# A transformer layer with experts on eight cores: the attention's run-in in another order, with more idle matmuls

## The chip, the cores and the metric

The kernel runs as one program on the eight cores of one Trainium2 chip, two dies of four cores. Each core works for itself, without exchange with the others. The metric is device time in microseconds (us) of the slowest core. In the text PE is the matmul engine (TensorE), DVE the vector engine, ACT the scalar engine, POOL GpSimd and SP the engine that issues most DMAs; "granted clock" is the share of 2.4 GHz that PE is given, 1.00 or 0.50.

## The reference

The input is 4 sequences of 2048 tokens with 256 features. The layer norms and the routed experts (16 of them, 4 per token, and a shared one) follow the attention and are left out here.

```python
def mha(xin, wq, bq, wk, bk, wv, bv, wo, bo):      # 8 heads of 16
    q, k, v = (xin @ w.T + b for w, b in ((wq, bq), (wk, bk), (wv, bv)))
    scores = einsum('bshd,bthd->bhst', q, k) / sqrt(DK)
    a = softmax(scores, axis=-1)
    return einsum('bhst,bthd->bshd', a, v).reshape(b, s, DH) @ wo.T + bo

def holt(x, alpha, beta):                          # level and trend, along the sequence
    def step(carry, xt):
        level, trend = carry
        nl = alpha * xt + (1 - alpha) * (level + trend)
        nt = beta * (nl - level) + (1 - beta) * trend
        return (nl, nt), nl
    ...

x1 = layernorm(xh + mha(xh, ...first weights), g1, be1)        # xh: first 128 features
xsh = holt(x, 0.1, 0.1)[:, :, :128]
x2 = layernorm(xsh + mha(xsh, ...second weights), g2, be2)
y = concatenate([x1, x2], axis=-1)
x = layernorm(x + layernorm(y + relu(y @ w_ff1.T + b1) @ w_ff2.T + b2))
x = layernorm(x + experts(x))
```

## The kernel before

Two cores share a sequence. Each computes keys and values of all 2048 tokens and queries of its own 1024. A *unit* is one head, one chunk of 512 queries and one of the two branches (plain, smoothed): 32 units, each with 16 score matmuls of 128 keys by 512 queries (`score`, L356), the exponential on ACT (L590) and the weighted sum of values (`weigh`, L373).

Scores want the row's maximum subtracted, so a first pass finds it: `max_scores` (L339) makes 128 queries by 512 keys, 16 matmuls to a unit, two at a time into one of two bank pairs (`p_pair`), and DVE reduces each pair of 1024 columns to one (`take_max`, L613). The 16 maxima of a unit are joined by `split_max`, turned and loaded into the last row of the queries by SP (`load_rows`). This pass runs `LEAD` = 31 matmuls ahead of the scores; the 31 that stand ahead of the first score are the *run-in*.

For precision keys and queries are split into a high and a low part, stacked as rows by DMAs: the rows 0 to 63 of `k_rows` and `q_rows` serve the first 1024 keys (half 0), the rows 64 to 127 the other 1024 (half 1). SP stacks keys (`stack_keys`, three DMAs for each half), POOL queries (`stack_queries`, six, half 1 first). One semaphore for each head counts the keys of both halves and one the queries; `wait_stacked` waits for all of them. `half_of(m)` = (m + 32) % 2 sets the half of matmul m, so that the two of a pair take different halves of the rows.

What stands ahead: `WARM_UPS` matmuls on zeros, six projections (chunks) of 512 tokens in the order `QK_ORDER` (keys of half 1, queries, keys of half 0), each taken by ACT (high part, L578) and then by DVE (low part, L661), which frees the bank (`parts_ready`); then 16 matmuls for values, which DVE takes in two steps (L632). `attention_plan` writes the order of the run-in as a list that PE, ACT and DVE each walk in order:

- `states` and `join_states`: the states of the smoothing at 16 block ends, from DMA-loaded blocks (`holt_loaded`); the sum stands ahead of the first maximum, the joining behind the first pair;
- `level_states` and `levels` (four each): the smoothed tokens of one chunk, taken by ACT (L546);
- `keep_busy`: a matmul of 128 columns on the features whose result nobody reads, from the third pair on behind every pair.

Which two bank pairs are used follows from the place in the order (`dve_at`, `act_at`).

Of the kernel before, what the change touches and what calls it, by code (L numbers as in the profile page):

```python
# [4 lines left out]
F32 = mybir.dt.float32  # L5
# [8 lines left out]
DH = D // 2  # L14
KC = D // 128
H, DK = 8, 16
T = 128
# [29 lines left out]
STACK = HALVES * len(Q_PART)  # L47
# [3 lines left out]
LEVELS_FIRST, LEVELS_STRIDE = QUAD, 8  # L51
WARM_UPS = 2
# [18 lines left out]
def half_of(m):  # L71

    return (m + LEAD + 1) % HALVES


def attention_plan():
# [14 lines left out]
    for i in range(NT // V_TILES):  # L91
        dve_at["v", 0, i * V_TILES] = len(dve_at)
        at[6 + 3 * i, 12] = ("v", 1, i * V_TILES)
# [11 lines left out]
    run_in.append(("states",))  # L105
    made = 0
    for m in range(LEAD):
        if m == HALVES:
            run_in.append(("join_states",))
        if m % LEVELS_STRIDE == LEVELS_FIRST and len(act_at) < NCH:  # L110
            act_at["levels", len(act_at)] = len(act_at)
            run_in.append(("level_states", len(act_at) - 1))
        block(m, run_in)
        if m % HALVES and m > LEVELS_FIRST:
            run_in.append(("keep_busy",))
        if made < len(act_at) and ((m + 1 - LEVELS_FIRST) % LEVELS_STRIDE == LEVELS_STRIDE // 2 or m == LEAD - 1):
            run_in.append(("levels", made))
            made += 1
# [14 lines left out]
def attention(nc, a, shared, handed, early):  # L133
# [11 lines left out]
    with ExitStack() as ctx:  # L145
# [39 lines left out]
            sem("qk_made"), sem("hi_made"), sem("parts_ready"), [sem(f"stacked{h}") for h in range(H)])  # L185
        first_queries, later_queries = ([sem(f"{k}_queries{h}") for h in range(H)] for k in ("first", "later"))
# [15 lines left out]
        def stack_keys(queue, h, half):  # L202

            for j, part in enumerate(K_PART):
                queue.dma_start(ks[SIDE * half + j:SIDE * (half + 1):ROW_STEP, h, :].bitcast(F32),
                                k_part[part][h:DH:H, half * KEYS:(half + 1) * KEYS].bitcast(F32)).then_inc(stacked[h], 16)
# [10 lines left out]
        def stack_queries(queue, h, done):  # L217

            for half in (1, 0):
                for j, part in enumerate(Q_PART):  # L220
                    queue.dma_start(qs[SIDE * half + j:SIDE * (half + 1):ROW_STEP, h, :].bitcast(F32),  # L221
                                    q_part[part][h:DH:H, :].bitcast(F32)).then_inc(done, 16)

        def wait_stacked(engine, h, branches):

            engine.wait_ge(stacked[h], 16 * STACK * branches)
            engine.wait_ge(first_queries[h], 16 * STACK)
            if branches == 2:
                engine.wait_ge(later_queries[h], 16 * STACK)
# [64 lines left out]
        def _(pe):  # L294
# [13 lines left out]

            def project_qk(bank, branch, i):
# [16 lines left out]
            def max_scores(m):  # L326

                branch, c, h = unit_of(m // MAX_JOBS)
                j = m % MAX_JOBS
                half, t, kc = half_of(m), j // 2 % TC, j // 2 // TC  # L330
                side = m % 2
                if j == 0 and c == 0:
# [1460 lines left out]
```

## Time and profile before

| | |
|---|---|
| time, median of 3 runs | 667.43 us (663.12 to 713.86) |
| time of the profiled execution | 666.08 us |
| span of its slowest core, core 0 | 664.3 us |
| spans of the eight cores | 650.2 to 664.3 us |
| PE busy on core 0 | 610.4 us (92%) |
| DVE, ACT, POOL busy | 493.1, 384.2, 168.5 us |

The span is the time from a core's first to its last instruction; the profiled execution's time is that of the slowest core with start and end around it. Busy shares are over the whole span, and stages differ.

### The profile page before, as it was taken

The numbers are of one execution on the slowest core, as the hardware profiler recorded it, in microseconds if no ns is written. First come the engines' busy times: TensorE is split into PE (matmuls) and PEld (weight loads), VectorE is DVE, ScalarE is ACT, GpSimd is POOL, SyncE is SP. The second block draws the span as 40 slices with busy tenths as digits, with TensorE's granted clock in tenths as the row PEclk, the third lists the DMA queues.
The fourth block names the chain that finished last, engine by engine and source line by source line (L and its number), as shares of the span: only waits on it lengthen the run. The fifth ranks groups of instructions, "written<-read, shape, count | busy, mean of one in ns | idle before, by whom it ended". The sixth has DMA issues, their size and how long they took to land. (4 is left out here: it accounts for less than half of the span.)

```text
span 664.3 us, 10051 instructions; the slowest of 8 cores (650.2 to 664.3 us)
## 1 busy us (share of the span) xinstructions
PE 610.4 (92%) x3634; PEld 335.4 (50%) x3634; DVE 493.1 (74%) x665; ACT 384.2 (58%) x727; POOL 168.5 (25%) x208
## 2 busy tenths in 40 slices
PE   8997999999989999999999998899897898999994
PEld 4452333333323333333333332488776786888883
DVE  5568888877888988988978885368876869554444
ACT  3017887777777877878868878577531242222221
POOL 4994101121394430000000001222003523333220
PEclk9689999999999999999999999999897999999998
DMA  7545110000243321100000000291013122334321
GB/s 200 149 126 129 41 35 0 1 2 1 48 130 98 109 64 42 26 1 0 1 2 1 1 1 1 70 325 66 1 14 99 42 56 54 59 65 94 64 34 33
DMA packets 39753, 38.01 MB, mean 57 GB/s; under 512 B 24198, under 2 KB 28312, under 8 KB 39672
## 3 DMA queue, kind: packets, MB, share of 16 engines
q1 hardware_dynamic: 35544, 28.17, 18.2%
q0 software_dynamic: 4016, 9.19, 4.8%
q8 instruction: 30, 0.49, 0.3%
q14 instruction: 19, 0.16, 0.1%
q10 hardware_dynamic: 144, 0.00, 0.0%
HBM read 23.51 MB, written 1.11 MB: 37 GB/s over the span
## 5 line engine op out<-in xcount | busy, mean ns | idle before, releaser
L613 DVE TENSOR_REDUCE max_part<-p_pair 128x1 f32<-128x1024 f32 x256 | 305.4, 1221 | 57.9 <-PE p_pair L339 56.5
L590 ACT ACTIVATE prob<-p_score 128x512 f32<-128x512 f32 x512 | 270.8, 603 | 77.3 <-PE p_score L356 77.3
L339 PE MATMUL p_pair<-k_rows,q_rows 63*128 63x512 f32 x512 | 198.2, 467 | 18.4 <-ACT prob L590 5.2
L356 PE MATMUL p_score<-q_rows,k_rows 64*128 64x512 f32 x512 | 199.8, 464 | 2.8 <-ACT prob L590 2.8
L339 PEld LDWEIGHTS p_pair<-k_rows,q_rows 63*128 63x128 f32 x512 | 83.3, 187 | 192.1 <-ACT prob L590 143.1
L373 PE MATMUL p_av<-prob,v_ones 128*32 128x512 f32 x1024 | 136.4, 604 | 2.4 <-ACT prob L590 0.7
L356 PEld LDWEIGHTS p_score<-q_rows,k_rows 64*128 64x128 f32 x512 | 82.5, 184 | 12.8 <-ACT prob L590 12.5
L1387 DVE TENSOR_TENSOR act_lo<-gated,act_hi 128x512 fp32r<-128x512 f32 x52 | 48.3, 928 | 47.8 <-ACT act_hi L1276 47.6
L1291 ACT ACTIVATE gated<-p_unit 128x512 f32<-128x512 f32 x36 | 21.6, 599 | 106.2 <-PE p_unit L1086 83.8
L1668 POOL TENSOR_TENSOR gated<-gated,cw_all 128x512 f32<-128x512 f32 x32 | 43.9, 1376 | 112.6 <-ACT gated L1291 70.3
L1084 PE MATMUL p_unit<-h_feat,w_experts_high 128*128 128x512 f32 x144 | 58.2, 404 | 7.0 <-DVE gated L1379 7.0
L1085 PE MATMUL p_unit<-h_feat,w_experts_high 128*128 128x512 f32 x144 | 57.8, 401 | 0.0
L1086 PE MATMUL p_unit<-h_feat,w_experts_low 128*128 128x512 f32 x144 | 57.8, 401 | 0.0
L221 POOL DMA_DIRECT2D q_rows<-y_feat x96 | 46.0, 486 | 32.4 <-PE p_score L356 21.3
L1084 PE MATMUL p_acc<-w_experts_high,act_hi 128*128 128x256 f32 x144 | 41.5, 288 | 5.2 <-DVE act_lo L1387 5.1
L1276 ACT ACTIVATE act_hi<-gated 128x512 fp32r<-128x512 f32 x52 | 32.7, 628 | 22.9 <-DVE gated L1379 15.0
L830 POOL TENSOR_TENSOR z_scale<-z_var_eps,z_power 128x8 f32<-128x8 f32 x1 | 1.7, 1667 | 159.6 <-DVE z_var_eps L682 159.6
L1086 PE MATMUL p_acc<-w_experts_high,act_lo 128*128 128x256 f32 x144 | 40.6, 282 | 0.0
L1085 PE MATMUL p_acc<-w_experts_low,act_hi 128*128 128x256 f32 x144 | 40.5, 281 | 0.0
L373 PEld LDWEIGHTS p_av<-prob,v_ones 128*32 128x32 f32 x1024 | 20.8, 108 | 35.6 <-issue 19.5
L1379 DVE TENSOR_TENSOR gated<-p_unit,gated 128x512 f32<-128x512 f32 x36 | 24.6, 682 | 16.9 <-POOL gated L1668 16.8
L1084 PEld LDWEIGHTS p_unit<-h_feat,w_experts_high 128*128 128x128 f32 x144 | 27.6, 192 | 12.6 <-DVE gated L1379 7.7
(193 smaller groups left out, 704.2 us busy)
## 6 DMA issues: line engine op xcount, KB each, us to landing
cw_all<-cw_kept SPq DMA_DIRECT2D x32, 256.0 KB, 4.8
w_raw<-in_experts SPq DMA_DIRECT2D x17, 384.0 KB, 13.2
k_rows<-k_part SPq DMA_DIRECT2D x96, 64.0 KB, 2.1
q_rows<-y_feat POOLq DMA_DIRECT2D x96, 64.0 KB, 2.6
q_rows<-max_neg SPq DMA_DIRECT2D x128, 0.5 KB, 2.0
ff_raw<-in_ff POOLq DMA_DIRECT2D x8, 256.0 KB, 4.1
x_feat<-in_x_feat SPq DMA_DIRECT2D x4, 256.0 KB, 5.7
x_in<-in_x_own SPq DMA_DIRECT2D x2, 512.0 KB, 7.2
```

The costliest lines, as they stand in the source:

```text
L221: queue.dma_start(qs[SIDE * half + j:SIDE * (half + 1):ROW_STEP, h, :].bitcast(F32), q_part[part][h:DH:H, :].bitcast(F32)).then_inc(done, 16)
L339: done = nc.tensor.matmul(banks[:, side, :], qs[row:row + MAX_ROW, h, q0:q0 + T], ks[row:row + MAX_ROW, h, kc * C:(kc + 1) * C], start=Tru ...
L356: nc.tensor.matmul(bank[:, :], ks[row:row + SIDE, h, key:key + T], qs[row:row + SIDE, h, c * C:(c + 1) * C], start=True, stop=True).then_i ...
L373: last = nc.tensor.matmul(p_av[32 * j:32 * j + 2 * DK, :], va[branch][:, col:col + 2 * DK], prob[quad % 2][:, j, :], start=(quad == 0), st ...
L590: nc.scalar.activation(prob[k // QUAD % 2][:, k % QUAD, :], bank[:, :], ACT.Exp, scale=1.0 / DK ** 0.5).then_inc(act_read, 1)
L613: nc.vector.reduce_max(mpart[n % 2][:, t, kc:kc + 1], pair, AX.X).then_inc(dve_read, 1)
L1084: nc.tensor.matmul(dst, lhs[0], rhs[0], start=start, stop=False)
L1085: nc.tensor.matmul(dst, lhs[0], rhs[1], start=False, stop=False)
L1086: return nc.tensor.matmul(dst, lhs[1], rhs[0], start=False, stop=stop)
L1276: nc.scalar.activation(act_hi[side][:, :], gated[side][:, :], ACT.Copy).then_inc(high_made, 1)
L1387: nc.vector.tensor_tensor(act_lo[side][:, :], gated[side][:, :], act_hi[side][:, :].bitcast(F32), ALU.subtract).then_inc(operand, 1)
L1668: nc.gpsimd.tensor_tensor(gated[side][:, :], gated[side][:, :], cwb[:, n % CW_BUFS, :], ALU.mult).then_inc(weighted, 1)
```

## The change

It rewrites the run-in and what stands ahead of it, and leaves the rest of the program as it is.

- The first unit's 16 maxima go by key halves: the first four pairs read half 1 alone, the next four half 0 (`max_of`). A pair now holds the two key chunks of one half. From the second unit on the halves alternate as before.
- Semaphores for stacked keys and queries are split by half; the first pair waits for half 1, the fifth for half 0.
- The values go into the run-in list, the state sums from ahead of the first pair to behind it, the joining behind the third pair. The level pieces go one by one behind pairs, two of three, from the fifth pair on.
- Idle matmuls have 256 columns (`IDLE`): one between two chunks, in the run-in one behind the second and the fourth pair and then behind every third. `WARM_UPS` is 3.

```diff
-STACK = HALVES * len(Q_PART)
+STACK = len(Q_PART)
-LEVELS_FIRST, LEVELS_STRIDE = QUAD, 8
-WARM_UPS = 2
+LEVELS_FIRST, LEVELS_STRIDE = QUAD, 3
+IDLE = 256
+WARM_UPS = 3
...
-def half_of(m):
-
-    return (m + LEAD + 1) % HALVES
+def max_of(m):
+
+    j = m % MAX_JOBS
+    if m < MAX_JOBS:
+        half = 1 - j // HALF_TILES
+        return half, j % HALF_TILES // 2, j % 2, half
+    return (m + LEAD + 1) % HALVES, j // 2 % TC, j // 2 // TC, j // 2 // TC
...
-    run_in.append(("states",))
-    made = 0
+    for i in range(NT // V_TILES):
+        values(i)
+    pieces = 0
     for m in range(LEAD):
-        if m == HALVES:
-            run_in.append(("join_states",))
-        if m % LEVELS_STRIDE == LEVELS_FIRST and len(act_at) < NCH:
-            act_at["levels", len(act_at)] = len(act_at)
-            run_in.append(("level_states", len(act_at) - 1))
         block(m, run_in)
-        if m % HALVES and m > LEVELS_FIRST:
-            run_in.append(("keep_busy",))
-        if made < len(act_at) and ((m + 1 - LEVELS_FIRST) % LEVELS_STRIDE == LEVELS_STRIDE // 2 or m == LEAD - 1):
-            run_in.append(("levels", made))
-            made += 1
+        pair = m // HALVES
+        if m % HALVES == 0:
+            continue
+        if pair in (0, 2):
+            run_in.append(("join_states",) if pair else ("states",))
+        elif pair < LEVELS_FIRST:
+            run_in.append(("keep_busy", False))
+        elif (pair - LEVELS_FIRST) % LEVELS_STRIDE == 2 or pieces == 2 * NCH:
+            run_in.append(("keep_busy", True))
+        else:
+            i = pieces // 2
+            if pieces % 2 == 0:
+                act_at["levels", i] = len(act_at)
+            run_in.append(("levels" if pieces % 2 else "level_states", i))
+            pieces += 1
...
-        def wait_stacked(engine, h, branches):
+        def wait_stacked(engine, h, branches, half):
 
-            engine.wait_ge(stacked[h], 16 * STACK * branches)
-            engine.wait_ge(first_queries[h], 16 * STACK)
+            engine.wait_ge(stacked[half][h], 16 * STACK * branches)
+            engine.wait_ge(first_queries[half][h], 16 * STACK)
...
+            def idle(bank, src, columns):
+
+                nc.tensor.matmul(bank[:, 0:columns], src[:, 0:T], src[:, 0:columns], start=True, stop=True)
+
...
-                if j == 0 and c == 0:
-
-                    wait_stacked(pe, h, branch + 1)
+                if m < MAX_JOBS:
+                    if m % HALF_TILES == 0:
+
+                        wait_stacked(pe, h, 1, half)
+                elif m % MAX_JOBS == 0 and c == 0:
+
+                    for i in range(HALVES):
+                        wait_stacked(pe, h, branch + 1, i)
...
-            def keep_busy():
-
-                nc.tensor.matmul(p_av[:, 2 * DH:3 * DH], xT[:, 0:T], xT[:, 0:DH], start=True, stop=True)
+            def keep_busy(states_read):
+
+                if not states_read:
+
+                    pe.wait_ge(parts_ready, QK_CHUNKS)
+                idle(p_av if states_read else p_act[SCORES - 1], xT, IDLE)
...
                 project_qk(p_act[i % SCORES], 0, i).then_inc(qk_made, 1)
-            for t0 in range(0, NT, V_TILES):
-                project_v(0, t0)
-
-            pe.wait_ge(parts_ready, QK_CHUNKS)
+                if i < QK_CHUNKS - 1:
+                    idle(p_av, xT[:, c * C:(c + 1) * C], IDLE)
```

PE's order from the values to the first level piece, before. The values are the matmuls that write `p_pair` from `w_qkv`, the pairs of maxima those that write it from `k_rows`; the state sums read `holt_first` and `x_half`, the joining `state_parts`, the idle matmuls `x_feat`, the level pieces `holt_state` and `holt_lin`.

```order
L321 MATMUL p_pair<-w_qkv,x_feat 128x128 x16
L425 MATMUL p_av<-holt_first,holt_carry 32x128
L428 MATMUL p_av<-x_half,holt_lout 32x128 x16
L339 MATMUL p_pair<-k_rows,q_rows 128x512 x2
L436 MATMUL p_av<-state_parts,quad_sum 32x128
L339 MATMUL p_pair<-k_rows,q_rows 128x512 x2
L449 MATMUL p_score<-holt_state,holt_states 128x512
L339 MATMUL p_pair<-k_rows,q_rows 128x512 x2
L441 MATMUL p_av<-x_feat 128x128
L339 MATMUL p_pair<-k_rows,q_rows 128x512 x2
L441 MATMUL p_av<-x_feat 128x128
L456 MATMUL p_score<-holt_lin,x_half 128x128 x4
```

The sums stand right behind the values, and the first level piece behind the second pair.

The same stretch of PE now, up to the first level piece.

```order
L340 MATMUL p_pair<-w_qkv,x_feat 128x128 x16
L362 MATMUL p_pair<-k_rows,q_rows 128x512 x2
L448 MATMUL p_av<-holt_first,holt_carry 32x128
L451 MATMUL p_av<-x_half,holt_lout 32x128 x16
L362 MATMUL p_pair<-k_rows,q_rows 128x512 x2
L326 MATMUL p_score<-x_feat 128x256
L362 MATMUL p_pair<-k_rows,q_rows 128x512 x2
L459 MATMUL p_av<-state_parts,quad_sum 32x128
L362 MATMUL p_pair<-k_rows,q_rows 128x512 x2
L326 MATMUL p_score<-x_feat 128x256
L362 MATMUL p_pair<-k_rows,q_rows 128x512 x2
L477 MATMUL p_score<-holt_state,holt_states 128x512
```

A pair stands right behind the values, four pairs and two idle matmuls ahead of the first level piece.

PE's order in the warm-ups and the chunks, now; before, the two warm-ups and the six chunks (L315) followed each other without anything between.

```order
L326 MATMUL p_av<-prob 128x512 x3
L334 MATMUL p_score<-x_feat,w_by_dim 128x512
L326 MATMUL p_av<-x_feat 128x256
L334 MATMUL p_score<-x_feat,w_by_dim 128x512
L326 MATMUL p_av<-x_feat 128x256
L334 MATMUL p_score<-x_feat,w_by_dim 128x512
```

Behind each chunk but the last stands an idle matmul on that chunk's features. The orders of DVE, ACT, POOL and SP are the same as before.

## Rows read from the trace of the kernel before

**Rows 1.** Cores of the profiled run: span and mean granted TensorE clock.

```profile
core 0: 664.3 us, clock 0.976
...
core 3: 656.5 us, clock 0.982
```

**Rows 2.** Score matmul on cores 0 and 3: durations, first and last start.

```profile
L356 PE MATMUL p_score<-q_rows,k_rows x16: 386/491/501, 48.6 to 59.3; 64*128 64x512 f32 x16
...
L356 PE MATMUL p_score<-q_rows,k_rows x27: 387/496/502, 41.2 to 59.8; 64*128 64x512 f32 x27
```

**Rows 3.** Stretches of core 0: busy by engine, granted clock, DMA.

```profile
core 0: us, PE busy (x) PEld busy (x) DVE busy (x) ACT busy (x) POOL busy (x), PEclk, DMA share, GB/s
17.10:20.40 3.30, 1.69 (x37) 1.06 (x36) 1.29 (x2) 0.28 (x1) 3.01 (x7) 1.00 0.75 216
20.40:37.90 17.50, 17.45 (x49) 9.63 (x50) 9.96 (x9) 0.86 (x2) 16.16 (x28) 0.51 0.39 117
37.90:48.50 10.60, 10.60 (x52) 6.11 (x50) 8.29 (x7) 1.20 (x2) 9.82 (x18) 1.00 0.44 123
```

**Rows 4.** The same of core 1, core 2 and core 7.

```profile
24.00:28.00 4.00, 4.00 (x16) 2.90 (x16) 2.45 (x2) 0.00 (x0) 3.65 (x7) 0.50 0.40 113
...
19.70:40.40 20.70, 20.64 (x99) 11.79 (x99) 17.79 (x16) 2.06 (x4) 19.36 (x34) 1.00 0.50 142
...
24.60:28.00 3.40, 3.40 (x15) 2.72 (x14) 2.04 (x2) 0.19 (x1) 3.40 (x7) 0.51 0.66 199
```

**Rows 5.** Timeline of core 0: start, length, what, idle time before.

```profile
15.72 1.29 DVE L632 TENSOR_TENSOR v_ones<-p_pair,b_v 128x512 f32<-128x512 f32 x2 [0.37 <-PE p_pair L321]
...
17.45 1.29 DVE L632 TENSOR_TENSOR v_ones<-p_pair,b_v 128x512 f32<-128x512 f32 x2 [0.44 <-PE p_pair L321]
...
17.87 0.37 PE L425 MATMUL p_av<-holt_first,holt_carry 2*32 2x128 f32 x2 [0.46 <-DMA holt_state<-in_holt_state]
...
18.18 1.08 PE L428 MATMUL p_av<-x_half,holt_lout 128*32 128x128 f32 x32
...
20.45 0.50 PE L339 MATMUL p_pair<-k_rows,q_rows 63*128 63x512 f32 x2 [1.19 <-DMA k_rows<-k_part]
...
21.00 2.52 DVE L613 TENSOR_REDUCE max_part<-p_pair 128x1 f32<-128x1024 f32 x2 [2.26 <-PE p_pair L339]
```

**Rows 6.** Timeline of core 2, PE, at the upper level.

```profile
19.76 0.50 PE L339 MATMUL p_pair<-k_rows,q_rows 63*128 63x512 f32 x2 [0.74 <-DMA k_rows<-k_part]
...
22.00 0.50 PE L339 MATMUL p_pair<-k_rows,q_rows 63*128 63x512 f32 x2
22.43 0.49 PE L441 MATMUL p_av<-x_feat 128*128 128x128 f32 x2
22.85 0.50 PE L339 MATMUL p_pair<-k_rows,q_rows 63*128 63x512 f32 x2
...
40.41 0.74 PE L356 MATMUL p_score<-q_rows,k_rows 64*128 64x512 f32 x2
```

**Rows 7.** Queries' DMAs: issues (core 0); all: KB, median us to landing.

```profile
14.04 3.10 POOL L221 DMA_DIRECT2D q_rows<-y_feat  x6 [8.87 <-DVE y_feat L661]
...
q_rows<-y_feat POOLq DMA_DIRECT2D x96, 64.0 KB, 2.6
```

**Rows 8.** Timeline of core 0, PE, in the experts' stage.

```profile
561.31 0.39 PE L1085 MATMUL p_unit<-h_feat,w_experts_high 128*128 128x512 f32 x1
561.54 0.40 PE L1086 MATMUL p_unit<-h_feat,w_experts_low 128*128 128x512 f32 x1
```

**Rows 9.** Timeline of core 0: warm-ups, first chunk, a later chunk's passes.

```profile
1.32 3.78 PE L481 MATMUL p_av<-prob 128*128 128x512 f32 x4 [1.32 <-POOL prob L769]
6.00 1.19 PE L315 MATMUL p_score<-x_feat,w_by_dim 128*128 128x512 f32 x1 [0.90 <-DMA x_feat<-in_x_feat]
...
10.93 0.19 PEld L315 LDWEIGHTS p_score<-x_feat,w_by_dim 128*128 128x128 f32 x1 [0.24 <-issue]
11.37 0.19 PEld L315 LDWEIGHTS p_score<-x_feat,w_by_dim 128*128 128x128 f32 x1 [0.26 <-issue]
```

**Rows 10.** Timeline of core 0, PE, at the lower level.

```profile
24.17 0.79 PE L339 MATMUL p_pair<-k_rows,q_rows 63*128 63x512 f32 x2
...
24.89 0.79 PE L441 MATMUL p_av<-x_feat 128*128 128x128 f32 x2
```

More of the change, by code:

```diff
@@ L184, in attention @@
         qk_made, hi_made, parts_ready, stacked = (
-            sem("qk_made"), sem("hi_made"), sem("parts_ready"), [sem(f"stacked{h}") for h in range(H)])
-        first_queries, later_queries = ([sem(f"{k}_queries{h}") for h in range(H)] for k in ("first", "later"))
+            sem("qk_made"), sem("hi_made"), sem("parts_ready"), [[sem(f"stacked{i}_{h}") for h in range(H)] for i in range(HALVES)])
+        first_queries, later_queries = (
+            [[sem(f"{k}_queries{i}_{h}") for h in range(H)] for i in range(HALVES)] for k in ("first", "later"))
         states_summed, parts_taken, states_joined, states_set = (
@@ L205, in stack_keys @@
                 queue.dma_start(ks[SIDE * half + j:SIDE * (half + 1):ROW_STEP, h, :].bitcast(F32),
-                                k_part[part][h:DH:H, half * KEYS:(half + 1) * KEYS].bitcast(F32)).then_inc(stacked[h], 16)
+                                k_part[part][h:DH:H, half * KEYS:(half + 1) * KEYS].bitcast(F32)).then_inc(stacked[half][h], 16)
         def turn_weights(branch):
@@ L472, in _ @@
             jobs = {"max": max_scores, "o_sum": sum_quads, "o_tok": outputs_to_tokens,
[L473 to L474 removed]
+                    "o_feat": outputs_to_features, "project": project_out, "v": project_v, "y_turn": turn_first, "level_states": level_of_states, "levels": levels, "turn": levels_to_tokens, "states": sum_states, "join_states": join_states, "keep_busy": keep_busy,
                     "qk": lambda branch, i: project_qk(act_bank(("qk", branch, i)), branch, i).then_inc(act_full, 1)}
@@ L480, in _ @@
             for i in range(WARM_UPS):
-                nc.tensor.matmul(p_av[:, :], prob[0][:, 0, 0:T], prob[0][:, 0, :], start=True, stop=True)
+                idle(p_av, prob[0][:, 0, :], C)
             pe.wait_ge(w_loaded, 16)
@@ L609, in take_max @@
                     return
-                n, j = m // MAX_JOBS, m % MAX_JOBS
-                t, kc = j // 2 % TC, j // 2 // TC
+                n = m // MAX_JOBS
+                _, t, _, col = max_of(m)
                 pair = full(("max", m // 2))[:, :, :].rearrange("p a c -> p (a c)")
-                nc.vector.reduce_max(mpart[n % 2][:, t, kc:kc + 1], pair, AX.X).then_inc(dve_read, 1)
+                nc.vector.reduce_max(mpart[n % 2][:, t, col:col + 1], pair, AX.X).then_inc(dve_read, 1)
             def split_max(n):
@@ L698, in take_first @@
                 for i in range(2):
-                    wait_stacked(dve, H - 1, BRANCHES)
+                    for half in range(HALVES):
+                        wait_stacked(dve, H - 1, BRANCHES, half)
                     nc.vector.tensor_copy(yT[0][:, i, :], banks[:, i, :]).then_inc(norm_step, 1)
@@ L722, in _ @@
             dve.wait_ge(bv_loaded, 16)
-            for t0 in range(0, NT, V_TILES):
-                take_v(0, t0)
             for job in RUN_IN:
@@ L750, in split @@
                     for h in range(H):
-                        wait_stacked(pool, h, 1)
+                        for half in range(HALVES):
+                            wait_stacked(pool, h, 1, half)
                 pool.wait_ge(act_read, ACT_AT["qk", 1, i] + 1)
```

18 lines of the change are left out of this document (9 added, 9 removed).

## The prediction

> **What bounds the kernel now.** I read the cores view first. The time is that of the slowest core, and core 0 ends at 664.3 us while core 3 needs 656.5 [rows 1]; the run that was profiled took 666.08 us, so 1.8 us lie outside the span. The next question is where core 0 loses its time, and the row of the score matmul answers it: its first score starts at 48.6 us, that of core 3 at 41.2 [rows 2]. From there to the end core 0 takes 664.3 - 48.6 = 615.7 us and core 3 takes 656.5 - 41.2 = 615.3. The difference between the cores thus arises before the first score, in the run-in, which the change rewrites; the long part behind it is equal within 0.4 us.
>
> Inside the run-in the stretches of core 0 show the cause [rows 3]: from 20.4 to 37.9 us the granted clock is 0.51, so the lower of the two levels (1.2 GHz), although PE is busy 17.45 of 17.50 us; in the stretch ahead of it the clock is 1.00 (2.4 GHz). Core 1 stands at 0.50 in the same place, and core 7 has a short fall, at 0.51 from 24.6 to 28.0 us [rows 4]. What PE did just before it fell: 1.69 us of work in 3.30 us [rows 3]. The timeline says why: the state sums run from 18.18 for 1.08 us, and then PE sits idle 1.19 us until the stacked keys land and the first pair of maxima starts at 20.45 [rows 5].
>
> What the fall costs: core 0 takes 48.6 - 20.45 = 28.1 us from the first pair to the first score [rows 2, 5], and core 2, at the upper level throughout [rows 4], takes 40.41 - 19.76 = 20.6 [rows 6]. That is 7.5 us for 17.5 us at the lower level, 0.43 us for each. At the upper level the run-in is PE's: pair, idle matmul, pair follow each other at 22.00, 22.43, 22.85 without a gap.
>
> **The change, part by part.** *First maxima by key halves.* The first pair now needs only half 1 of keys and queries, three DMAs of each instead of six. On core 0 the queries' six issues stand from 14.04 over 3.10 us, so the third is out at about 15.6, and landing takes 2.6 us in the median [rows 7]: 18.2. The keys of half 1 wait for two chunks only and are issued ahead of that. The bank needs the first group of values taken, 15.72 + 1.29 = 17.0 [rows 5]. So the first pair starts at 18.2 instead of 20.45; the bounds are 17.6 (a faster landing) and 19.7 (the projections late, below).
>
> The price is on PE. Until now the two matmuls of a pair took rows 0 to 62 and rows 64 to 126, and ran at once: both stand in one record of 0.50 us, and the pair takes 0.43 from its start to the next [rows 6]. Now both read the same half of the rows, for the 8 pairs of the first unit. No pair of this kind is in the trace. The bounds are 0 (they overlap all the same) and another 0.43 each (as if each were a pair); I take 0.23, the step between two 512-column matmuls that follow each other through the whole array, 561.31 to 561.54 [rows 8]. 8 x 0.23 = 1.8 us, between 0 and 3.4. The Trainium skill, "TensorE: Matmul & The Clock Gate", Part 3 (Packing small matmuls), says that matmuls run concurrently when they lie in distinct row groups, which speaks against putting a pair into one. The 0.50 us for two agrees with it; by the row the term is 1.8 us, without the rule it would be 0.
>
> *State sums between pairs.* They leave the stretch ahead of the first pair, where the wait for DMAs covered them, and go behind it: 0.3 + 1.08, so 1.4 us more on PE [rows 5]. The joining only moves one pair later.
>
> *Idle matmuls.* Thirteen of 128 columns go (the order has them one by one), at 22.43 to 22.85 = 0.42 us each [rows 6]: -5.5 us. Five of 256 columns come; I estimate the wider one at 0.63, half again, since its weight load stays as it is, and at most 0.84: +3.2 us (to 4.2). The pieces of the levels are the same eight, at other places.
>
> From first pair to first score at the upper level: 20.6 - 5.5 + 3.2 + 1.4 + 1.8 = 21.5 us (19.7 to 24.0). DVE needs 15 maxima at some 1.2 us (2.52 for two [rows 5]), 18.4 us, and stays inside. It has to take the second values first, until 18.74 [rows 5]; PE's four early pairs with what lies between them fill 4 x 0.66 + 1.4 + 0.3 + 2 x 0.63 = 5.6 us, DVE's four maxima 4.9, so DVE delays none of the later pairs by more than some tenths.
>
> *Third warm-up and idle matmuls between chunks.* Two warm-ups end at 5.10, and PE then waits 0.90 us for the features [rows 9]. The third adds half of 3.78, less that wait: about 1 us on the first chunk. The chunk's two passes step by 0.44 us at the upper level (10.93 to 11.37, rows 9), so five idle matmuls of half a chunk add 5 x 0.44 = 2.2 us of PE time, twice that at the lower level. What hides it: the fourth chunk, on which the queries' DMAs wait, is held by the features' landing and by ACT and DVE in turn. If that cover fails, values end 1.5 us later and the first pair starts at 19.7 instead of 18.2. I take none of it on the path, and 0 to 1.5 for the range. SP's and POOL's queues keep their order; the more numerous semaphores are only read.
>
> *Clock.* I take it that it stays up. Before, the stretch from the values' end to the first pair held 1.69 us of work in 3.30; now from 18.2 to about 24 PE has 5.6 us in under 6. What is against it stands with the rivals.
>
> Sum for core 0: first score at 18.2 + 21.5 = 39.7 instead of 48.6, so 8.9 us earlier. Core 0 then ends at 39.7 + 615.7 = 655.4, core 3 at 655.0 by the same run-in. Time: 666.08 - 8.9 = **657.2 us**. The median shown, 667.43, is 1.35 above the profiled run; against it the gain is 1.5%. On a core that never fell the gain is only 40.4 - 39.7 [rows 6], under 1 us: the whole effect is that of the cores which fell.
>
> **The rivals.** *The clock falls in the new run-in too, for as long.* For it: the first pairs do little per microsecond in a shared half of the rows, and a clock that fell stayed low on core 0 with PE busy all the time [rows 3]. One core of eight is enough, since the slowest counts. Price 17.5 x 0.43 = 7.5 us: 664.7 us.
>
> *It falls and comes back soon.* As on core 7, 3.4 us at the lower level [rows 4]: 3.4 x 0.43 = 1.5 us, 658.7. The Trainium skill, same page, Part 1 (The HAM clock gate), says that activity releases the throttle; by that a busy PE would get its clock back at once. Core 7 agrees; core 0 does not, busy and low for 17.5 us, so a busy PE alone does not decide.
>
> *Slower than before.* A fall just behind the values that lasts to the first score: a pair takes 24.17 to 24.89 = 0.72 us at the lower level [rows 10] against 0.43, a factor of 1.67. From 21 us on, 18.7 us of the run become 31.3, and the first score comes at 52.3 instead of 48.6: 669.8 us. It decides from 8.9 / 0.43 = 20.7 us at the lower level on a core with a long rest. Against it: the longest stretch seen is 17.5 us.
>
> *The change does not bring the first pair forward.* Projections late (19.7) and dear pairs (24.0): first score at 43.7, 661.2 us.
>
> **How the numbers follow.** Forecast 0.45; long fall 0.25; short fall 0.15; late projections 0.08; slower 0.07. The range goes down to 653.5, which the lower bound of the run (1.8 less) and the scatter of runs of before (663.12 to 667.43) reach, and up to 666, which takes in the long fall and its scatter; the fall to the end is left out. About 2% is what a measurement of this kernel can tell from no change; 2% under 667.43 is 654.1, reached only at the end of the range: faster 0.09. Slower by over 2% would need 680.8, above every case: 0.02. Within 2%: 0.89.
>
> **What would show it.** The first pair at about 18 us with no wait for keys of half 0; first scores near 40 us on all cores and a granted clock of 1.00 in 20 to 40 us; pairs of the first unit at about 0.66 us, later ones at 0.43; from first score to end some 610 to 616 us as now. I am wrong if a core shows 0.50 for many microseconds in that stretch, or if the part behind the first score grows.

## The result, and the profile after

The changed kernel takes 683.49 us (median of 4 runs, 682.37 to 685.88), the kernel before on the same chip 665.97 (median of 4). The ratio is 1.0303 with a 95% interval of 1.0217 to 1.0388: 3% slower. The forecast was 657.2 us in a range of 653.5 to 666.0, so both the sign and the size are wrong. (Ratios here leave out executions in which the clock disturbed some of the cores, and are blank where too few are left; medians hold them all.)

The cores view of the profiled execution, 684.40 us, answers to [rows 1]. Now all eight cores end between 672.1 and 682.6 us; before, five of them needed less than 657.

```profile
core 0: 678.4 us, clock 0.929
...
core 3: 672.1 us, clock 0.940
core 4: 682.6 us, clock 0.922
```

The score matmuls divide the span, as [rows 2] did. First and last start of all 512, on the slowest core of after and then on that of before:

```profile
L379 PE MATMUL p_score<-q_rows,k_rows x512: 387/492/793, 54.9 to 438.3; 64*128 64x512 f32 x171
```

```profile
L356 PE MATMUL p_score<-q_rows,k_rows x512: 386/492/503, 48.6 to 421.3; 64*128 64x512 f32 x171
```

The first score comes at 54.9 us instead of 48.6 (6.3 later). From the first to the last score it takes 383.4 us instead of 372.7 (10.7 more). Behind the last score 244.3 stand against 243.0 (1.3 more). The three add up to the 18.3 us between 684.40 and 666.08. So the loss has two places, and the larger one lies where the change altered no instruction.

The page of core 4 has the granted clock in 40 slices of 17 us; in the slices of 0.8 up to the tenth lies what is new:

```profile
PEclk9656888888999999999999999899988989999998
```

Its stretches say what happened there. Columns are as in [rows 3]; the granted clock stands behind the POOL column.

```profile
10.00:26.00 16.00, 16.00 (x95) 10.55 (x94) 10.23 (x13) 3.29 (x6) 11.41 (x21) 0.83 0.74 212
26.00:60.00 34.00, 33.76 (x91) 16.51 (x89) 18.55 (x18) 6.13 (x11) 29.75 (x48) 0.51 0.48 134
60.00:174.00 114.00, 107.94 (x608) 38.99 (x600) 83.44 (x82) 77.88 (x150) 9.91 (x9) 0.81 0.07 15
174.00:400.00 226.00, 214.38 (x1362) 75.62 (x1360) 194.48 (x191) 178.12 (x345) 46.47 (x76) 1.00 0.15 39
```

Core 0 of before in the third of these stretches:

```profile
60.00:174.00 114.00, 106.28 (x664) 39.63 (x664) 92.75 (x92) 86.23 (x165) 11.81 (x11) 1.00 0.07 15
```

Two things are read from them. First, **a third clock level, 0.81**, beside the 1.00 and 0.50 of the profile of before: in 114 us PE is as busy as before and gets through 608 matmuls instead of 664. The clock record of the trace has it on all eight cores, from 10.3 to 13.3 us up to 173.2 to 174.4. Second, **a fall to 0.50 inside the run-in**, 34 us long on core 4 (26.6 to 60.7) where that of core 0 before was 17.5 [rows 3]. With it the first score comes at 49.1 to 54.9 us on the eight cores.

At the lower level the run-in is PE's. The timeline of core 4 shows two pairs there, each with what follows:

```profile
28.27 1.22 PE L362 MATMUL p_pair<-k_rows,q_rows 63*128 63x512 f32 x2
29.42 2.07 PE L484 MATMUL p_score<-holt_lin,x_half 128*128 128x128 f32 x8
...
31.43 1.22 PE L362 MATMUL p_pair<-k_rows,q_rows 63*128 63x512 f32 x2
32.58 1.22 PE L326 MATMUL p_av<-x_feat 128*128 128x256 f32 x2
```

A pair of one half takes 28.27 to 29.42 = 1.15 us, against 0.72 for a pair of both halves at the same level [rows 10].

### The profile page after: what moved, and what is told of

It reads as the page before. It is cut to its first block and busy times, and to the rows that moved or that the text cites. A ratio compares the mean times of both kernels' runs of the same rounds, so it can differ in the third digit from the quotient of the medians.

```text
span 682.6 us, 10078 instructions; the slowest of 8 cores (672.1 to 682.6 us)
## 1 busy us (share of the span) xinstructions
PE 637.7 (93%) x3630; PEld 346.4 (51%) x3630; DVE 497.1 (73%) x665; ACT 384.0 (56%) x727; POOL 169.2 (25%) x208
## 5 line engine op out<-in xcount | busy, mean ns | idle before, releaser
L362 PE MATMUL p_pair<-k_rows,q_rows 63*128 63x512 f32 x512 | 206.3, 484 | 12.9 <-ACT prob L615 6.5
L379 PE MATMUL p_score<-q_rows,k_rows 64*128 64x512 f32 x512 | 204.1, 477 | 2.8 <-ACT prob L615 2.8
L362 PEld LDWEIGHTS p_pair<-k_rows,q_rows 63*128 63x128 f32 x512 | 88.5, 197 | 197.1 <-ACT prob L615 149.4
L396 PE MATMUL p_av<-prob,v_ones 128*32 128x512 f32 x1024 | 144.5, 637 | 2.3 <-ACT prob L615 0.7
L379 PEld LDWEIGHTS p_score<-q_rows,k_rows 64*128 64x128 f32 x512 | 86.2, 192 | 12.8 <-ACT prob L615 12.5
L1412 DVE TENSOR_TENSOR act_lo<-gated,act_hi 128x512 fp32r<-128x512 f32 x52 | 51.4, 989 | 48.6 <-ACT act_hi L1301 48.4
```

The source lines that it names most:

```text
L362: done = nc.tensor.matmul(banks[:, side, :], qs[row:row + MAX_ROW, h, q0:q0 + T], ks[row:row + MAX_ROW, h, kc * C:(kc + 1) * C], start=Tru ...
L379: nc.tensor.matmul(bank[:, :], ks[row:row + SIDE, h, key:key + T], qs[row:row + SIDE, h, c * C:(c + 1) * C], start=True, stop=True).then_i ...
L396: last = nc.tensor.matmul(p_av[32 * j:32 * j + 2 * DK, :], va[branch][:, col:col + 2 * DK], prob[quad % 2][:, j, :], start=(quad == 0), st ...
L1412: nc.vector.tensor_tensor(act_lo[side][:, :], gated[side][:, :], act_hi[side][:, :].bitcast(F32), ALU.subtract).then_inc(operand, 1)
```

## Experiments

Three theories stood for 0.81: the idle matmuls between chunks bring it (A), the third warm-up does (B), or the new run-in does (C); within A, that what they read counts (A1) or only how densely they come (A2). For the falls to 0.50: one key half per pair (H), or the order and the idle matmuls around the pairs (O), and of these the pairs without an idle matmul behind them (G) or the wait and the state sums around the first pair (W). Other letters are explained where the expectations use them; no run has the number e13.

One execution shows one draw of the clock, so the runs are read over all their executions. The cores come in neighbouring pairs (0 and 1, 2 and 3, ...) that are at 0.81 together.

- "At 0.81" counts the pairs whose two mean clocks are both under 0.948 (the profile of after has 0.922 to 0.940). Where both means are 0.92 or more, they fit the 160 us at 0.81 of that profile; a lower mean stands for more time at a low clock. Of the first kind are all 14 pairs of the changed kernel, 13 of the 15 of e5 and 10 of the 24 of before; the pairs counted in e1, e6, e12 and e14 to e17 are all of the second.
- "Long fall" counts the cores of the other pairs with a mean clock under 0.970. That is a stand-in for the length of the fall, which only profiles show: of the 20 such cores in the profiles 17 have 27 us or more at 0.50 in the run-in and three 13.7 to 23.9, and four cores just above 0.970 have 27 to 31.
- The runs stand on several chips; each ratio is to the kernel before in the same session.

| kernel | median us | ratio to before, 95% | at 0.81 | long fall |
|---|---|---|---|---|
| before, 88 executions | 663.8 to 668.8 | | 24 of 352 | 51 of 656 |
| changed | 683.5 | 1.0303 (1.0217 to 1.0388) | 14 of 16 | 1 of 4 |
| e1 no chunk idles | 672.7 | | 2 of 16 | 19 of 28 |
| e2 chunk idles alone | 660.5 | 0.9992 (0.9944 to 1.0039) | 1 of 40 | 1 of 78 |
| e3 all idles on zeros | 669.7 | 1.0147 (1.0003 to 1.0291) | 0 of 16 | 13 of 32 |
| e4 third warm-up alone | 678.1 | | 3 of 16 | 1 of 26 |
| e5 start, old run-in | 683.9 | 1.0285 (1.0245 to 1.0325) | 15 of 16 | 0 of 2 |
| e6 new run-in alone | 672.2 | 1.0110 (1.0058 to 1.0163) | 2 of 16 | 9 of 28 |
| e7 e6, both halves | 671.6 | 1.0103 (1.0054 to 1.0151) | 1 of 16 | 12 of 30 |
| e8 e3, wider idles | 671.4 | | 2 of 16 | 5 of 28 |
| e9 e5, chunk idles on zeros | 658.0 | 0.9875 (0.9768 to 0.9982) | 4 of 16 | 0 of 24 |
| e10 e2, wider zero idles | 663.5 | 0.9939 (0.9885 to 0.9993) | 3 of 40 | 0 of 74 |
| e11 e9, wider zero idles | 660.4 | 0.9954 (0.9906 to 1.0003) | 0 of 40 | 0 of 80 |
| e12 one half, old order | 673.0 | 1.0105 (1.0039 to 1.0170) | 2 of 40 | 36 of 76 |
| e14 e7, sums first | 666.5 | 1.0030 (0.9979 to 1.0081) | 2 of 40 | 18 of 76 |
| e15 e7, idle after every pair | 667.1 | 0.9998 (0.9952 to 1.0044) | 6 of 40 | 0 of 68 |
| e16 e14, start on zeros | 664.4 | 0.9970 (0.9915 to 1.0025) | 2 of 40 | 7 of 76 |
| e17 all mended | 662.5 | 0.9946 (0.9911 to 0.9982) | 4 of 44 | 0 of 80 |
| e18 e9 again | 659.3 | 0.9901 (0.9870 to 0.9933) | 0 of 32 | 1 of 64 |

### What brings 0.81

**e1, the idle matmuls between chunks taken out of the changed kernel.**

```diff
-                if i < QK_CHUNKS - 1:
-                    idle(p_av, xT[:, c * C:(c + 1) * C], IDLE)
```

> The changed kernel without the five idle matmuls between chunks; third warm-up and the whole new run-in stay. Theory A (the idle matmuls between chunks bring the granted clock of 0.81 that all eight cores show from 10 to 174 us): no stretch at 0.81, the scores from the first to the last take about 371 to 373 us again instead of 383, and the time is some 655 to 666 us, depending on whether a core falls to 0.50 in the run-in. Theory B (the third warm-up brings it): 0.81 stays from about 11 us, time 675 to 684. Theory C (the run-in's order and its wider idle matmuls cost it): 0.81 appears later, from 20 us on, time 675 to 684.

**e2, those five alone, in the kernel before** (`project_qk(...)` and then one of 256 columns, five times).

> The kernel before with the five idle matmuls of 256 columns between chunks added, and nothing else. Theory A: 0.81 on all cores from about 11 us to about 174, scores 10 to 13 us longer from first to last, time 675 to 685 us. Theory B: no 0.81, time 663 to 668 as before. Theory C: the same as B.

**e4, the third warm-up alone, in the kernel before** (`WARM_UPS = 3`).

> The kernel before with a third warm-up matmul, on zeros as the others, and nothing else. Theory A: no 0.81, time 660 to 670 us; the clock may fall to 0.50 in the run-in on other cores than before. Theory B: 0.81 from about 11 us, time 675 to 685. My own sum had about 1 us on the first chunk and nothing on the path, so 664 to 667 us.

Without the idle matmuls 0.81 is gone from all but 2 of 16 pairs, both of one execution of 706.0 us, but alone they bring it to 1 of 40, and the warm-up alone to 3 of 16 (in three of its four executions, hence 678.1 us); before had 6 of 52 in the same session. (e2's 660.5 us lies below every range of its expectation.) So neither A nor B alone gives the 14 of 16 of the changed kernel. What e1 keeps is the other loss: 19 of its 28 other cores have a long fall, and its time misses theory A's 655 to 666 us by that.

**e5, both in the kernel before:** the start of the change, with the old run-in.

```diff
-WARM_UPS = 2
+WARM_UPS = 3
...
                 project_qk(p_act[i % SCORES], 0, i).then_inc(qk_made, 1)
+                if i < QK_CHUNKS - 1:
+                    nc.tensor.matmul(p_av[:, 0:256], xT[:, c * C:c * C + T], xT[:, c * C:c * C + 256], start=True, stop=True)
```

> The kernel before with the third warm-up and the five idle matmuls between chunks together, each of which alone left no core of its profile at 0.81; the run-in is that of before. Theory S: the two together are what brings 0.81, the run-in has no part in it. Then most of the four pairs of neighbouring cores show a mean clock of 0.92 to 0.945 in most executions, as 14 of the 16 pairs of the changed kernel's four executions did, and the time is 672 to 684 us. Theory J: it takes the new run-in behind them too. Then at most one pair in an execution shows it, falls to 0.50 in the run-in last at most 17 us as in the profile of before, and the time is 655 to 668 us.

Theory S (the start brings it): 15 of 16 pairs and 683.9 us. The run-in isn't needed for it, and theory C falls (e6, below, has 2 of 16). Stretches of core 4 of this run: the upper level while the first chunks run, then 0.81 for as long as in the changed kernel.

```profile
5.70:9.70 4.00, 3.13 (x11) 1.48 (x9) 2.03 (x3) 1.37 (x2) 0.00 (x0) 1.00 0.82 133
11.90:15.00 3.10, 3.10 (x9) 1.76 (x8) 1.50 (x3) 1.37 (x2) 0.56 (x1) 0.81 1.11 288
62.00:172.00 110.00, 104.05 (x584) 37.13 (x584) 81.52 (x80) 76.42 (x147) 9.90 (x9) 0.81 0.07 16
176.00:400.00 224.00, 212.48 (x1348) 74.88 (x1347) 192.78 (x188) 176.34 (x341) 46.47 (x76) 1.00 0.15 39
```

**e3, all idle matmuls of the changed kernel on zeros** (`prob[0][:, 0, :]`, which the warm-ups read, in place of `xT`).

> The changed kernel whose idle matmuls, between chunks and in the run-in, read a tile of zeros instead of the features; order, shapes and waits are the same. If what brings 0.81 hangs on the data that PE works on (theory A1): no 0.81, time 655 to 666 us. If it hangs on how densely PE is busy, whatever the data (theory A2): 0.81 from 10 to 174 us as before, time 680 to 686. The Trainium skill, TensorE: Matmul & The Clock Gate, Part 1, tells of a peak-current limit that takes a die to 13/16 of the clock when three of its cores run dense matmuls, and says that operands of all zeros don't trip it; by that A1 holds.

**e9, e5 with its five idle matmuls on zeros:** same instructions and columns.

```diff
-                    nc.tensor.matmul(p_av[:, 0:256], xT[:, c * C:c * C + T], xT[:, c * C:c * C + 256], start=True, stop=True)
+                    nc.tensor.matmul(p_av[:, 0:256], prob[0][:, 0, 0:T], prob[0][:, 0, 0:256], start=True, stop=True)
```

> The kernel that has only the start of the change (third warm-up and five idle matmuls between chunks, run-in of before), with the five idle matmuls reading zeros instead of the inputs: same instructions, same columns, other data. It had 15 of 16 pairs of neighbouring cores at a mean clock of 0.92 to 0.945 and took 683.9 us. Theory D: what the idle matmuls read counts. Then at most 2 of 16 pairs show that clock, and the time is 655 to 667 us. Rival N: only how closely the matmuls follow each other counts. Then nearly all pairs show it, and the time is 678 to 686 us.

The same stretches of core 4, with zeros:

```profile
5.70:9.70 4.00, 3.46 (x10) 1.72 (x9) 1.49 (x2) 0.84 (x2) 0.00 (x0) 1.00 0.97 292
11.90:15.00 3.10, 3.10 (x14) 2.01 (x13) 1.91 (x3) 1.67 (x3) 0.80 (x2) 1.00 0.93 214
62.00:172.00 110.00, 103.62 (x646) 38.31 (x642) 89.84 (x89) 83.73 (x161) 15.35 (x19) 1.00 0.08 15
```

PE is no less busy than in e5 (3.46 of 4.00 us, then 3.10 of 3.10) and stays at 1.00. Theory D (what the idle matmuls read counts): the ratio goes from 1.0285 to 0.9875, by what five instructions read. e5 and e9 ran on different chips; e8 below, whose idle matmuls read zeros too, ran on e5's chip in its session and has 2 of 16. The four pairs at a low clock here are those of one execution, of 723.8 us; e18 has none in 32. The run expected at most two, so the count misses while the time does not. e3 agrees with none of 16: its ratio is 1.0147 where the changed kernel's is 1.0303, with an interval that begins at 1.0003; what it keeps is the falls, on 13 of 32 cores. The zeros lie in another tile than the inputs, and no run reads other values from the same place.

The Trainium skill, "TensorE: Matmul & The Clock Gate", Part 1 (The HAM clock gate), states a peak-current limiter that takes a whole die to 13/16 of the clock once three of its cores run dense matmuls, holds it while the load lasts, and isn't tripped by all-zero operands. The level (13/16 is 0.81) and the zeros agree with these runs. Three points don't, and there the measurements decide: in the profile of before all eight cores keep PE at least 99.63 of 106.00 us busy from 62 to 168 us and stand at 1.00; in the third execution of the changed kernel cores 0 and 1 stand at 0.987 and 0.963 with cores 2 and 3 at 0.924 and 0.937, so it comes by pairs of cores; and the level ends near 174 us while PE goes on at 214.38 of 226.00 us busy.

### What lengthens the falls

**e6, the run-in of the change alone:** `WARM_UPS = 2` and no idle matmuls between chunks.

> The changed kernel with two warm-ups and without the five idle matmuls between chunks, so that of the change the run-in and its order of the first maxima are left. Theory S (0.81 comes from the start): no core at 0.81, falls to 0.50 of 24 to 44 us on most cores as in the run with the third warm-up and no idle matmuls between chunks, the slowest core at 664 to 673 us. Theory J (0.81 comes from the run-in with any start): cores at a mean clock of 0.92 to 0.945 as in the changed kernel, 676 to 686 us.

1.1% slower than before, within theory S's 664 to 673 us, but with long falls on 9 of 28 cores and not on most. The score matmuls up to 80 us on core 0, which doesn't fall, and on core 6, which does, and the stretch of that fall:

```profile
L379 PE MATMUL p_score<-q_rows,k_rows x57: 387/492/501, 40.2 to 79.8; 64*128 64x512 f32 x57
```

```profile
L379 PE MATMUL p_score<-q_rows,k_rows x27: 387/498/791, 60.8 to 79.9; 64*128 64x512 f32 x27
```

```profile
19.30:67.10 47.80, 45.63 (x141) 22.16 (x143) 23.50 (x21) 6.68 (x13) 35.52 (x58) 0.50 0.41 120
```

The fall of core 6 begins at 19.3 us, ahead of its first pair. The first pairs of core 0 and of core 6, with the idle time before them in brackets:

```profile
18.25 0.70 PE L362 MATMUL p_pair<-k_rows,q_rows 63*128 63x512 f32 x2 [1.21 <-DMA k_rows<-k_part]
```

```profile
21.22 1.22 PE L362 MATMUL p_pair<-k_rows,q_rows 63*128 63x512 f32 x2 [4.77 <-DMA k_rows<-k_part]
```

The other core of this profile that falls, core 4, waits 4.48 us there and stands at 0.50 for 41.0 us from 21.0 us on; the six that don't fall wait at most 1.21 us. The change has moved the state sums out of this wait, so that PE has nothing to do in it. It isn't the only way into a fall: in the profile of e3 four cores that don't wait there fall from 25.9 to 33.4 us on.

**e7, both halves back into a pair; e12, one half per pair in the kernel before.** The same part, undone in the one and done alone in the other (`max_of` in place of `half_of` there).

```diff
     j = m % MAX_JOBS
-    if m < MAX_JOBS:
-        half = 1 - j // HALF_TILES
-        return half, j % HALF_TILES // 2, j % 2, half
     return (m + LEAD + 1) % HALVES, j // 2 % TC, j // 2 // TC, j // 2 // TC
...
-                if m < MAX_JOBS:
-                    if m % HALF_TILES == 0:
-
-                        wait_stacked(pe, h, 1, half)
-                elif m % MAX_JOBS == 0 and c == 0:
+                if m % MAX_JOBS == 0 and c == 0:
```

With this the first pair of e7 waits for the rows of both halves again.

> The kernel of the run-in alone, with one thing put back: the two maxima of a pair are of the two key halves again, in the first unit too, so that they lie beside each other on the array (step 0.23 us in the profile of before, 0.43 us in the changed one). Theory H: pairs of one half leave half of the rows idle, and the clock stays at 0.50 because of that. Then falls to 0.50 last at most 17 us on every core, as in the profile of before, and the time is 655 to 664 us. Rival O: it is the order of values, states and pieces between the pairs, not the halves. Then the falls last 24 to 44 us as in the run-in alone, and the time is within 3 us of that kernel's.

> The kernel before with one thing of the run-in changed: the first unit's maxima by key halves, so that both matmuls of a pair lie on the same rows of the array (the first half's eight tiles, then the second's); order of values, states and idle matmuls as before, two warm-ups, no idle matmuls between chunks. Theory H: the same rows are what keeps a fallen clock down. Then falls in the run-in of 24 to 48 us on some cores, and 668 to 674 us. Rival O: it is the new order of sums, pieces and idle matmuls. Then falls of at most 17 us, and 662 to 667 us, by the 1.8 us that the eight pairs cost at the upper level at most slower than before.

The steps that e7's expectation names stand in no profile: the two matmuls of a pair start within 0.01 us of each other on different halves (before) and 0.31 to 0.38 us apart on one half (core 0 of e6 and of the changed kernel).

e12 bears out theory H (one half per pair keeps the clock down): long falls on 36 of 76 cores instead of 51 of 656, in each of its ten executions, for 1.05%. On its core 0:

```profile
21.70:69.50 47.80, 46.62 (x125) 24.45 (x127) 23.50 (x21) 6.41 (x12) 33.90 (x55) 0.50 0.39 111
```

But e7 is no faster than e6, against theory H as sole cause: in its profile the longest fall is 34.1 us instead of 47.8, and six cores fall in the run-in instead of two. Something else of the new order is enough by itself. All eight cores of that profile wait 1.99 to 4.38 us ahead of the first pair.

**e8, e3 with the idle matmuls of the run-in 512 columns wide** (`C` for `IDLE` in `keep_busy`).

> The changed kernel with all its idle matmuls on zeros, and those of the run-in 512 columns wide instead of 256 (0.43 instead of 0.21 us at the upper level): one change beside the kernel with 256. Theory L: the falls of 24 to 38 us on five of eight cores there come from a run-in with too little for PE between pairs. Then no core stays at 0.50 for longer than 17 us, and the slowest is at 650 to 658 us. Rival W: the fall begins in the wait for the rows of the first pair and in the state sums, before the first idle matmul of the run-in, and only denser pairs could end it. Then about as many cores fall, and at 0.50 the wider idle matmuls add 0.43 us to each pair that has one: 668 to 675 us.

Neither theory L (too little for PE between pairs) nor rival W: no core falls in the run-in of the profiled execution (659.25 us), but 5 of 28 cores do in all. Beside 13 of 32 in e3, on another chip, that is too few to tell whether wider idle matmuls help; they aren't enough. Each costs 0.43 us: from first pair to first score a core without a fall takes 24.2 us instead of 22.0, with five of them.

**e14 and e15, one more part each beside e7:** the state sums ahead of the first pair, and an idle matmul after every pair with a piece.

```diff
+    run_in.append(("states",))
     pieces = 0
...
-            run_in.append(("join_states",) if pair else ("states",))
+            if pair:
+                run_in.append(("join_states",))
```

```diff
             pieces += 1
+            run_in.append(("keep_busy", True))
```

> The kernel of the run-in alone with both key halves in a pair, and besides the state sums back between the values and the first pair, where PE waits for rows anyway. Theory W: the wait for the first rows without work and the narrow sums right behind the first pair start the fall, at 19 to 23.5 us. Then falls in the run-in of at most 17 us and 660 to 666 us. Rival G: the fall is held up later, by the pairs that have no idle matmul. Then falls of 14 to 34 us as without this edit, and 668 to 674 us.

> The kernel of the run-in alone with both key halves in a pair, and besides an idle matmul of 256 columns after every pair that has a piece of the states, as every pair from the third on has one of 128 in the kernel before. Theory G: pairs without an idle matmul hold the clock down. Then falls in the run-in of at most 17 us, and 658 to 666 us. Theory W: the sums and the wait ahead of them start it. Then as many cores fall as without this edit, and at 0.50 each added idle matmul costs up to 0.57 us: 670 to 678 us.

Theory G (pairs without an idle matmul keep the clock down): in e15 no core of 68 has a long fall, against 18 of 76 in e14 in the same session. In its profile all eight cores fall, six of them for 13.7 to 17.1 us and two for 3.4; its 667.1 us lie 1 us above theory G's range. Core 7, in its fall and behind it:

```profile
23.70:37.40 13.70, 13.70 (x34) 6.30 (x32) 6.97 (x6) 1.01 (x3) 12.71 (x23) 0.50 0.39 118
37.40:45.00 7.60, 7.60 (x31) 3.60 (x30) 5.34 (x6) 0.60 (x1) 7.08 (x11) 1.00 0.27 78
```

PE is busy all the time here too, as it was nearly all the time through core 6's 47.8 us: a busy PE doesn't tell whether the clock comes back, what lies between the pairs does. The sums first (e14) leave falls of up to 37.5 us on the cores that fall, so theory W doesn't hold for how long. For how many fall the runs point its way without showing it: 18 of 76 cores against 12 of 30, and ratios of 1.0030 and 1.0103 whose intervals overlap. In the profiles three of e14's eight cores fall, which wait 0.42 to 1.54 us ahead of the first pair, and all of e15's, which wait 1.88 to 4.47. So in these run-ins a long wait goes with a fall, and e15 shows that what lies between the pairs sets how long it lasts.

The saving itself is there: a core of e14 without a fall takes 19.6 us from first pair to first score, where before takes 20.6 to 20.7.

### Versions

**e10 and e11: e2 and e9 with the idle matmuls of the old run-in 256 columns wide, on zeros.**

> The kernel before with the five idle matmuls between chunks on the inputs and two warm-ups (the run that took 660.5 us), and the idle matmuls of the run-in twice as wide (256 columns) and on zeros; nothing else of the change. Theory L: the falls in the run-in (17.1 us on one core there) come of too little between the pairs, and wider idle matmuls end them. Then no fall in the run-in over 7 us, and 654 to 659 us. Rival P: at the lower level PE is full already, so they lengthen each pair by 0.2 us and end nothing: 660 to 664 us.

> The kernel before with the third warm-up, the five idle matmuls between chunks on zeros, and the idle matmuls of the run-in 256 columns wide on zeros: the start of the change and a fuller run-in in the old order. Theory D and theory L together: at most 2 of 16 pairs at a mean clock of 0.92 to 0.945, no fall in the run-in over 7 us, 652 to 658 us. If idle matmuls on zeros do not keep the clock up, falls of 17 us and more on some cores and 660 to 668 us.

No long fall on 154 cores, but e11's profile has one of 10.2 us where at most 7 was expected, both times lie above the ranges given for theory L, and e11 is 2.4 us behind e9 on the same chip. From first pair to first score a core without a fall takes 23.3 to 23.4 us in both (core 5 of e11: 20.28 to 43.63), against 20.6 to 20.7 in e2 and e9 (core 5 of e9: 19.88 to 40.52). That is 2.7 us for thirteen wider idle matmuls, rival P's kind of price at the upper level too.

**e16, e17: e14 with the start of e9; that and e15's idle matmuls. e18: e9 once more.**

> The run-in with both halves in a pair and the state sums first, and the start of the change (third warm-up and five idle matmuls between chunks) with those on zeros: all of the change but the three parts that the runs speak against. If theory W holds, 654 to 660 us, within 3 us of the start on zeros in the old order (658.0); if theory G holds, falls of 14 to 34 us stay and it takes 664 to 672 us.

> All of the change with what the runs speak against put right: third warm-up and idle matmuls between chunks on zeros, both key halves in a pair, state sums ahead of the first pair, an idle matmul of 256 columns after every pair that has a piece. If theory G carries over, no fall in the run-in over 17 us, and since the start on zeros lets fewer cores fall at all, 655 to 661 us. If the wider work for PE between pairs costs more than the falls it ends, 661 to 667 us, as the run-in with it and the old start (667.1).

> The start on zeros in the old order once more, the same kernel as before: 656 to 661 us and a ratio of 0.985 to 0.995 if its gain is real; 661 to 666 us and a ratio within 0.995 to 1.005 if its first executions were the fortunate ones.

e16 keeps 7 long falls in 76 and takes 664.4 us, the near end of theory G's case. e17 has none in 80 and still takes 662.5, its dearer case: on a core without a fall 23.8 us lie between first pair and first score, against 20.6 to 20.7 in e18 on the same chip, and the times differ by as much. e18 confirms e9: third warm-up and idle matmuls between chunks, on zeros, in the run-in of before, 1.0% faster than the kernel before (0.9901), while the changed one is 3.0% slower, and the best of all. One of its executions, 669.82 us, still has a fall of 41.0 us on one core.

## Why the prediction was wrong

*What bounds the kernel: right in the main.* In the run-ins of before and of the change a core that does not fall starts its scores near 40 us (39.8 to 41.3 in e6), one that falls loses 0.45 us for each at 0.50 (e1: core 3, 44.3 us at 0.50, ends at 669.8; core 1, none, at 649.9), where 0.43 was taken. Behind the first score the cores were called equal within 0.4 us from two of them; over the eight of before it is 609.4 to 615.7 us, so the sum added the longest.

*The work of the run-in: right in its sum.* e6's core 0 at the upper level has the first pair at 18.25 (18.2 forecast) and the first score at 40.2 (39.7), so 22.0 us between them (21.5). Its six cores without a fall end at 648.3 to 657.1 us (655.0 to 655.4 forecast). The steps, from core 0 of e3, where a pair, an idle matmul and the next pairs follow each other at the upper level:

```profile
21.09 0.73 PE L362 MATMUL p_pair<-k_rows,q_rows 63*128 63x512 f32 x2
21.75 0.70 PE L326 MATMUL p_score<-prob 128*128 128x256 f32 x2
22.38 0.73 PE L362 MATMUL p_pair<-k_rows,q_rows 63*128 63x512 f32 x2
23.04 0.41 PE L459 MATMUL p_av<-state_parts,quad_sum 128*32 128x128 f32 x2
```

A pair of one half takes 0.66 us (0.43 + 0.23 forecast), an idle matmul of 256 columns 0.63 (0.63 forecast). In the changed kernel the first pair came at 18.7 to 19.8, the late case.

*"Clock: I take it that it stays up": the step that failed, for the run-in.* The sum of PE's work, 5.6 us in under 6, was taken for a clock that stays up. It was set beside the 3.30 us ahead of the old first pair, but it stands behind the new one; the wait ahead of it stayed, without the state sums, and on cores 4 and 6 of e6 it was 4.48 and 4.77 us. In e6 nine of 28 cores have a long fall. Three rivals had a fall, but the likeliest was priced at 17.5 us, "the longest stretch seen", which was the longest of one execution: over 88 executions of the kernel before 51 of 656 cores count as a long fall. The rival "slower", a fall up to the first score at 52.3 us for 669.8, comes nearest: e6 takes 672.2. That the time nearly fits is in part luck. On core 6 the first score is at 60.8 us, as first pair to first score took 39.6 us, 1.80 times the 22.0 at the upper level where 1.67 was taken; behind it stand 610.6 us where 615.7 were added. The rival had 0.07 because the run-in was judged by one core with a long rest, and not by how often one of eight falls.

*Third warm-up and idle matmuls between chunks, put at 0 to 1.5 us: the term that failed, and the larger loss.* As work they cost that: the first pair comes at 18.7 to 19.8 us, on e6's cores without a fall at 17.7 to 19.3. By the clock, 0.81 for some 160 us, they cost 2.85% (e5), 19 us, and no rival had it: the rule on 0.81 that the Trainium skill states was not weighed. Start and run-in don't add up: 2.85% (e5) and 1.1% (e6) against 3.0% for both. With the start on live data the old run-in falls too, and e5's first scores come at 50.6 to 53.9 us, nearly as late as the 49.1 to 54.9 of the changed kernel.

What stays open: what ends 0.81 after 160 us; why the start on zeros makes falls in the old run-in rarer (1 of 88 cores in e9 and e18, against 32 of 308 of before in their sessions), where the short wait ahead of the first pair, 0.17 to 0.33 us on six of e9's eight cores, is a candidate that no run tests by itself; and which property of what lies between two pairs lets the clock rise again. For the idle matmuls between chunks alone 1 of 78 cores (e2) against 4 of 92 of before in its session shows no difference.

## What to carry to other kernels

Filling PE's gaps at the start with idle matmuls on live data, here together with a third warm-up, can bring the 0.81 level on all cores for 160 us; the same instructions on zeros did not bring it, and made long falls rarer than in the kernel before. When a program runs on eight cores and the slowest counts, judge a stretch by how often one core of eight falls, from the mean clocks of all executions, not by the one profiled. Taking work out of a wait, as the state sums here, leaves PE idle in it, and in e6's profile the two cores that waited longest were the two that fell. And a saving of PE's work is worth less than a clock that stays up: e14 saves 1 us between first pair and first score and has long falls on 18 of 76 cores.

## What the runs showed of the hardware

- A third level of the granted clock, 0.81, starts 4 to 9 us after the upper level is reached (changed kernel and e5), on neighbouring cores within 0.3 us of each other, and ends 159 to 163 us later with PE as busy as before (after: core 0 10.9 to 173.8 us, core 6 13.1 to 174.1; e5: core 2 10.2 to 169.7).
- At 0.81 the score stage loses less than the clock: 608 matmuls for 664 in 114 us, 8% fewer. Why is not shown.
- With the third warm-up and the five idle matmuls, what these read decides: zeros 0 of 32 pairs (e18) and 4 of 16, all in one execution (e9), the inputs 15 of 16 (e5), with the same instructions.
- A core can be held at 0.50 for 47.8 us with PE 95% busy (45.63 of 47.80).
